# Blocks 12 and 13 of the spectral loop as half-array pairs, and one wait for ScalarE per group

## The chip, the cores and the metric

The kernel runs on one core of a Trainium2 chip. The metric is the device time of one execution in microseconds (us). A profile is one execution recorded instruction by instruction; times in it are counted from its start. The engines named here are TensorE (PE in the rows; its weight loads are PEld), VectorE (DVE), ScalarE (ACT), GpSimd (POOL) and SyncE (SP).

## The reference, cut to what matters

Two transformer-like layers on an image batch of 4 x 56 x 56 tokens with 128 channels. Layer 0 is a 7 x 7 neighbourhood attention and then a spectral filter over the tokens; layer 1 sums over rows and columns of the image and then runs a recurrence over the tokens. The change lies in the spectral filter:

```python
Vf = jnp.fft.rfft(phi, n=n, axis=0)          # 16 filters
Uf_p = jnp.fft.rfft(u, n=n, axis=1)          # the normalized tokens
Uf_m = jnp.fft.rfft(u * sgn3, n=n, axis=1)   # the same with alternating signs
U_plus = jnp.fft.irfft(Vf[None, :, :, None] * Uf_p[:, :, None, :], n=n, axis=1)[:, :sl]
...
out = jnp.einsum('btkd,k,kde->bte', U_plus, s, Mpp)
out = out + jnp.einsum('btkd,k,kde->bte', U_minus, s, Mpm)
```

Filters and channel matrices can be multiplied first: for every frequency there is one 128 x 128 complex matrix G = sum over k of Vf[k] * M[k] that acts on the spectrum of the tokens. The kernel forms these matrices and applies them.

## The kernel before, in words

The tokens are transformed (four interleaved sequences of 784 frequencies each, `LPH` = 4), the spectra go to HBM, and then the spectral loop runs over 49 chunks of 16 frequencies (`CHUNKS`, `CHUNK`). In a chunk c:

- `form(c, s, k)` makes block k of 16 of the matrices: 8 columns e of G (`E_BLOCK`) for all 16 frequencies. For each column, TensorE multiplies the stacked channel matrices `M_st` with the chunk's filters `V_c`. The rows of `M_st` lie twice 54 high, in the upper and the lower half of the array, one half for even and one for odd l. For k < `HALVES` each column is a pair of matmuls, 54 rows by 64 columns, one in each half of the array, which write to two banks (line 766). For k >= `HALVES` it is one matmul over all 118 rows with 128 columns, in which `V_c` holds zeros for the half that does not belong (line 771): 8 matmuls a block instead of 16.
- A block fills two PSUM banks, `bank[LANE[k]]` and `bank[3 + LANE[k]]`. ScalarE copies the first to `G` (line 1028), VectorE the second (line 1351), both in `keep_blocks`. There are three such lanes for blocks 0 to 11, and two are used for 12 to 15.
- `apply(c, s, k)` multiplies the formed matrices of the chunk before with the windows of the spectra, `E` (line 788), into `bank[6 + s]`. ScalarE copies this product to `y_out` (line 1038) and SyncE stores it. In ScalarE's list that copy stands between its copies of block 1 and of block 2 (`if k == 1`, from chunk 2 on).

TensorE's order is written out: in each pass the groups of `GROUPS`, (0, 1, 2), (3, 4, 5), (6, 7, 8), (9, 10, 11), (12, 13), (14, 15), one after the other, first `form` of the group's blocks for chunk c + 1, then `apply` of the same numbers for chunk c. The loop has two bodies (s = 0 and 1) and runs 24 times; the blocks of chunk 0 are formed ahead of it, and the last chunk is applied behind it.

`form` waits until the banks of block k are free: `USED_BEFORE[k]` names the block that used them, k - 3 in the middle (k - 2 for 14 and 15), and `g_kept_a` and `g_kept_v` count the copies of ScalarE and VectorE (lines 760 and 761). Inside the loop the counts are values in registers, for which a register operation stands ahead of the wait where the value is a new one. The same shape, a register operation that carries a wait and a matmul behind it, stands at lines 626 and 627 in the attention, where TensorE waits for VectorE's line 1183 (`qv_kept`) before the scores of line 636.

Of the kernel before, what the change touches and what calls it, by code (L numbers as in the profile page):

```python
# [62 lines left out]
SHIFTS = 2 * LPH - 1  # L63
E_BLOCK = 8
E_BLOCKS = C // E_BLOCK
HALVES = 12
GROUPS = [(0, 1, 2), (3, 4, 5), (6, 7, 8), (9, 10, 11), (12, 13), (14, 15)]
LANE = [k % 3 if k < HALVES else k % 2 for k in range(E_BLOCKS)]
USED_BEFORE = [k - 3 if 3 <= k < 14 else k - 2 if k >= 14 else (k - 2, k - 2, k - 5)[k] for k in range(E_BLOCKS)]
SPLIT_TOP = 4096.0  # L70


# [32 lines left out]
def build(nc, x, qkv_w, qkv_b, rpb, proj_w, proj_b, sigma, phi, M_u, M_plus, M_minus, log_w, gumbel,  # L105
          Wself, Wm, Wk, Wr, Vr, gamma, beta, out):
    with ExitStack() as ctx:
# [436 lines left out]
        def _(pe):  # L544
# [212 lines left out]
            def form(c, s, k):  # L757

                if not (isinstance(c, int) and USED_BEFORE[k] < 0):
                    pe.wait_ge(g_kept_a, E_BLOCKS * c + USED_BEFORE[k] + 1)  # L760
                    pe.wait_ge(g_kept_v, E_BLOCKS * c + USED_BEFORE[k] + 1)
                for x in range(E_BLOCK):
                    if k < HALVES:
                        for par, signal in enumerate((formed_a, formed_v)):
                            rows = slice(64 * par, 64 * par + ROWS)
                            mm = pe.matmul(bank[3 * par + LANE[k]][:, 2 * PART * x:2 * PART * (x + 1)], M_st[rows, E_BLOCK * k + x, :],  # L766
                                           V_c[s][rows, par].rearrange("p l f -> p (l f)"), start=True, stop=True)
                            if x == E_BLOCK - 1:
                                mm.then_inc(signal, 1)
                    else:  # L770
                        mm = pe.matmul(bank[3 * (x // 4) + LANE[k]][:, 4 * PART * (x % 4):4 * PART * (x % 4 + 1)],
                                       M_st[0:64 + ROWS, E_BLOCK * k + x, :],
                                       V_c[s][0:64 + ROWS].rearrange("p a l f -> p (a l f)"), start=True, stop=True)
                        if x % 4 == 3:
                            mm.then_inc(formed_a if x == 3 else formed_v, 1)
# [21 lines left out]
            for k in range(E_BLOCKS):  # L797
                form(0, 0, k)
            with nc.Fori(0, CHUNKS // 2, engines=[mybir.EngineType.PE], hint_back_edge=True,
                         head_slot={mybir.EngineType.PE: 0}) as i:  # L800
                for s in range(2):
                    c = 2 * i + s
                    pe.wait_ge(v_cut_out, c + 2)
                    for group in GROUPS:
                        for k in group:
                            form(c + 1, 1 - s, k)
                        for k in group:
                            apply(c, s, k)
# [90 lines left out]
        def _(act):  # L899
# [120 lines left out]
            def keep_blocks(c, s):  # L1020
# [4 lines left out]
                for k in range(E_BLOCKS):  # L1025
                    act.wait_ge(formed_a, E_BLOCKS * c + k + 1)
                    o, n = (even, E_BLOCK) if k < HALVES else (g, 4)
                    act.copy(o[:, :, E_BLOCK * k:E_BLOCK * k + n],  # L1028
                             bank[LANE[k]][:, :].rearrange("p (e n) -> p n e", e=n)).then_inc(g_kept_a, 1)
                    if k == 1 and not (isinstance(c, int) and c < 2):  # L1030
# [60 lines left out]
        def _(dve):  # L1091
# [4 lines left out]
            def link(ins):  # L1096

                count[0] += 1
                ins.then_inc(dve_set, 1)
                dve.wait_ge(dve_set, count[0])  # L1100
# [180 lines left out]
            def scales():  # L1281
# [5 lines left out]
                link(dve.reciprocal(nrm[:, 10:12], nrm[:, 8:10]))  # L1287
                link(dve.tensor_scalar(nrm[:, 10:12], nrm[:, 10:12], SPLIT_TOP, None, ALU.mult))
                link(dve.tensor_tensor(nrm[0:LPH * K, 12:13], nrm[0:LPH * K, 10:11], ker[:, 1:2], ALU.mult))
                link(dve.tensor_tensor(nrm[:, 13:14], nrm[:, 8:9], nrm[:, 9:10], ALU.mult))  # L1290
                link(dve.tensor_scalar(nrm[:, 16:20], small[:, 48:52], nrm[:, 13:14], SPLIT_TOP ** -2, ALU.mult, ALU.mult))
                for i in range(1, EXPERTS):
# [50 lines left out]
            def keep_blocks(c, s):  # L1343
# [4 lines left out]
                for k in range(E_BLOCKS):  # L1348
                    dve.wait_ge(formed_v, E_BLOCKS * c + k + 1)
                    o, n, at = (odd, E_BLOCK, 0) if k < HALVES else (g, 4, 4)  # L1350
                    dve.tensor_copy(o[:, :, E_BLOCK * k + at:E_BLOCK * k + at + n],  # L1351
                                    bank[3 + LANE[k]][:, :].rearrange("p (e n) -> p n e", e=n)).then_inc(g_kept_v, 1)

# [136 lines left out]
```

## Time and profile before

| | |
|---|---|
| time, 3 runs | 3732.16 us median, 3722.77 to 3735.62 |
| the profiled execution | 3730.22 us, span 3728.4 us |
| TensorE busy | 3287.7 us (88%) |
| ScalarE, VectorE busy | 1568.7 us (42%), 1518.4 us (41%) |
| GpSimd busy | 623.3 us (17%) |
| spectral loop | about 977 to 1645 us of the span |

The last 1680 us of the span are the recurrence, in which TensorE and ScalarE take turns; the change does not touch it. Busy shares are averages over very different stages, so the loop is read by itself: by busy time in a stretch of it, and by the rows of a single chunk. A matmul's duration in a row holds the time until its result is written, so matmuls overlap in the rows; how long a group takes is read from one start to the next. In a row that stands for several instructions, the duration runs from the first start to the last end.

### The profile page before, as it was taken

The page shows a single profiled execution, that of the slowest core. Times are in us where ns is not written, and L with a number is a line of the kernel's source. Part 1 is how long each engine was busy: PE and PEld are TensorE (multiplying, and loading weights), DVE is VectorE, ACT ScalarE, POOL GpSimd, SP SyncE. Part 2 cuts the span into 40 slices and gives each one's busy share as a digit, 9 for nine tenths or more (in the row PEclk, how much of TensorE's full clock was granted, in tenths as well). Part 3 has the DMA queues.
Part 4 walks back from the last instruction along what each step waited for, and adds up shares of the span by engine and source line. Part 5 has one row for each costly group of instructions (what it writes and reads, how often), then busy time and mean ns, then how long its engine had stood idle before and what let it go on. Part 6 is the DMA issues. An engine that isn't in the chain of part 4 may idle for free.

```text
span 3728.4 us, 165852 instructions
## 1 busy us (share of the span) xinstructions
PE 3287.7 (88%) x68813; PEld 1796.9 (48%) x68813; DVE 1518.4 (41%) x3464; ACT 1568.7 (42%) x5664; POOL 623.3 (17%) x754
## 2 busy tenths in 40 slices
PE   5999999987799999978767888888888888888888
PEld 3455555534588888868323333333333333333333
DVE  5767676686677777759884000000000000000000
ACT  3566575632466666632214333333333333333333
POOL 1011010125644444433020000000000000000000
PEclk8999999998799999988988999999999999999999
DMA  5000000035222222244000000000000000000000
GB/s 98 6 19 2 19 2 19 2 123 157 75 41 42 43 42 42 42 111 133 0 0 1 4 4 4 4 4 4 4 4 4 4 4 4 4 4 4 4 4 5
DMA packets 191635, 101.59 MB, mean 27 GB/s; under 512 B 127793, under 2 KB 179445, under 8 KB 189119
## 3 DMA queue, kind: packets, MB, share of 16 engines
q1 hardware_dynamic: 188584, 85.96, 9.8%
q0 software_dynamic: 2896, 13.64, 1.0%
q8 instruction: 89, 1.46, 0.2%
q14 instruction: 66, 0.53, 0.0%
HBM read 56.67 MB, written 42.14 MB: 27 GB/s over the span
## 4 chain that ended last, share of the span: by engine, by line
PE 29%; ACT 15%; issue 6%; DVE 3%; DVEq 0%; ACTq 0%; POOL 0%; POOLq 0%
PE bank L874 24%; ACT WORK L1080 14%; PE bank L580 1%; PE bank L858 1%; PE bank L866 1%; PE bank L595 1%; DVE N L1147 1%; PE bank L851 0%; DVE sums L1405 0%; PE bank L586 0%; DVE sums L1404 0%; DVE X L1421 0%; ACT A L1069 0%; DVE N L1158 0%; PE bank L840 0%
## 5 line engine op out<-in xcount | busy, mean ns | idle before, releaser
L883 PE MATMUL bank<-spread_w 128*32 128x512 f16 x11656 | 1157.4, 377 | 0.0
L874 PEld LDWEIGHTS bank<-WORK,WT 128*32 128x32 f32 x25088 | 494.7, 108 | 1121.2 <-ACT WORK L1080 1118.2
L1080 ACT ACTIVATE WORK<-bank 128x4 f32<-128x4 f32 x3136 | 542.9, 173 | 1156.8 <-PE bank L874 1156.8
L874 PE MATMUL bank<-WORK,WT 128*32 128x4 f32 x25088 | 769.9, 183 | 185.3 <-ACT WORK L1080 10.6
L1451 DVE COPY WORK<-bank 112x128 f32<-112x128 f32 x112 | 32.6, 291 | 1623.2 <-PE bank L866 1623.2
L1351 DVE COPY G<-bank 128x512 f32<-128x512 f32 x784 | 495.8, 684 | 164.3 <-PE bank L766 99.1
L1028 ACT COPY G<-bank 128x512 f32<-128x512 f32 x784 | 418.8, 594 | 231.2 <-PE bank L766 148.8
L788 PE MATMUL bank<-G,E 128*32 128x128 f32 x12544 | 407.8, 277 | 4.1 <-issue 4.0
L883 PEld LDWEIGHTS bank<-spread_w 128*32 128x32 f16 x11656 | 347.6, 99 | 0.0
L538 POOL TENSOR_TENSOR WORK<-X,WORK 128x112 f32<-128x112 f32 x112 | 53.4, 477 | 1758.9 <-ACT WORK L1080 1758.9
L788 PEld LDWEIGHTS bank<-G,E 128*32 128x32 f32 x12544 | 328.9, 110 | 25.3 <-issue 5.3
L766 PE MATMUL bank<-V_c,M_st 54*128 54x64 f16 x9408 | 183.2, 192 | 15.7 <-POOL V_c L481 14.6
L766 PEld LDWEIGHTS bank<-V_c,M_st 54*128 54x128 f16 x9408 | 159.8, 95 | 56.0 <-issue 55.1
L450 POOL TENSOR_TENSOR WORK<-A,unit 128x280 f32<-128x280 f32 x112 | 73.0, 653 | 603.6 <-PE bank L643 390.9
L636 PE MATMUL bank<-A 32*112 32x280 f32 x896 | 164.6, 445 | 6.8
L1226 DVE COPY WORK<-bank 120x448 f32<-120x448 f32 x224 | 130.3, 619 | 65.5 <-PE bank L658 64.3
L953 ACT ACTIVATE WORK<-WORK 112x280 f32<-112x280 f32 x224 | 116.5, 521 | 39.2 <-DVE WORK L1198 39.2
L953 ACT ACTIVATE A<-A,WORK 112x280 f32<-112x280 f32 x224 | 116.4, 521 | 38.5 <-DVE WORK L1198 38.5
L595 PE MATMUL bank<-SIDE,spread_w 128*128 128x448 f32 x224 | 105.6, 600 | 30.3 <-DVE SIDE L1152 28.5
L821 PE MATMUL bank<-untable,y_w 98*128 98x196 f32 x512 | 101.0, 363 | 35.1 <-DVE y_w L1382 34.7
L744 PE MATMUL bank<-table,xt 98*128 98x392 f32 x256 | 100.3, 546 | 33.3 <-DVE halves L1253 33.3
L922 ACT ACTIVATE SIDE<-N 128x448 f32 (+1 forms) x112 | 61.2, 577 | 146.3 <-DVE N L1147 146.1
(209 smaller groups left out, 3532.9 us busy)
## 6 DMA issues: line engine op xcount, KB each, us to landing
u_freq_d<-u_f POOLq DMA_DIRECT2D x16, 784.0 KB, 4.5
u_in<-u_freq_d SPq DMA_DIRECT2D x49, 256.0 KB, 3.0
y_freq_d<-y_out SPq DMA_DIRECT2D x196, 64.0 KB, 1.6
y_in<-y_freq_d SPq DMA_DIRECT2D x16, 784.0 KB
out_dram<-WORK SPq DMA_DIRECT2D x448, 14.0 KB
A<-in_x_dram SPq DMA_DIRECT2D x4, 1568.0 KB, 19.8
x_parked_d<-X SPq DMA_DIRECT2D x4, 1568.0 KB, 5.9
X<-x_parked_d SPq DMA_DIRECT2D x4, 1568.0 KB, 11.2
```

The lines of the kernel that those rows point to most:

```text
L595: pe.matmul(bank[5 + u % 3][:, 0:CH], spread_w[:, u, :], S2[:, 1, :], start=True, stop=True).then_inc(ln_spread, 1)
L636: pe.matmul(bank[i % 3][0:TP, 0:NK], qT[p, t, :], kpad[p, r0:r0 + KR, c0:c0 + KC], start=True, stop=True).then_inc(qk_mm, 1)
L766: mm = pe.matmul(bank[3 * par + LANE[k]][:, 2 * PART * x:2 * PART * (x + 1)], M_st[rows, E_BLOCK * k + x, :], V_c[s][rows, par].rearrange( ...
L788: mm = pe.matmul(bank[6 + s][32 * j:32 * j + 32, g * C:(g + 1) * C], left.rearrange("p m b n -> p (m b n)"), G[s][:, l % 2 * 2 + l // 2, 4 ...
L821: mm = pe.matmul(bank[2 * (n % 2) + h][:, (p % 2) * QUART:(p % 2 + 1) * QUART], y_w[:, n % 2, p, r, c * C:(c + 1) * C], untable[:, c, p, r ...
L874: mm = pe.matmul(bank[s][o:o + C // 4, B * t:B * t + B], WT[:, WV_R, o:o + C // 4], prev, start=False, stop=True, skip_group_check=True)
L883: pe.matmul(bank[6][o:o + C // 4, :], filler[:, o:o + C // 4], filler[:, 0:512], start=True, stop=True, skip_group_check=True)
L953: last = act.activation(logits[s][:, h, :], logits[s][:, h, :], ACT.Exp, bias=aneg[:, 4 * s + h:4 * s + h + 1], accum_out=aden[:, q % 2, t ...
L1028: act.copy(o[:, :, E_BLOCK * k:E_BLOCK * k + n], bank[LANE[k]][:, :].rearrange("p (e n) -> p n e", e=n)).then_inc(g_kept_a, 1)
L1080: act.activation(ys[:, s, B * t:B * t + B], bank[s][:, B * t:B * t + B], ACT.Sigmoid).then_inc(y_ready, 1)
L1226: dve.tensor_copy(probsT[0:120, s, c, :], bank[3 + c][0:120, 0:CH]).then_inc(p_kept_v, 1)
L1351: dve.tensor_copy(o[:, :, E_BLOCK * k + at:E_BLOCK * k + at + n], bank[3 + LANE[k]][:, :].rearrange("p (e n) -> p n e", e=n)).then_inc(g_k ...
```

## The change

Blocks 12 and 13 are formed as pairs, like blocks 0 to 11; 14 and 15 stay full-array blocks. The lanes do not change. And `form` waits for ScalarE only at the first block of a group (and at blocks 0 and 1), there for the last block of the group before, instead of waiting at each block for the one that used its banks. The waits for VectorE stay as they are.

```diff
-HALVES = 12
+HALVES = 14
 GROUPS = [(0, 1, 2), (3, 4, 5), (6, 7, 8), (9, 10, 11), (12, 13), (14, 15)]
-LANE = [k % 3 if k < HALVES else k % 2 for k in range(E_BLOCKS)]
+LANE = [k % 3 if k < 12 else k % 2 for k in range(E_BLOCKS)]
 USED_BEFORE = [k - 3 if 3 <= k < 14 else k - 2 if k >= 14 else (k - 2, k - 2, k - 5)[k] for k in range(E_BLOCKS)]
+USED_AHEAD = {0: -2, 1: -1, **{group[0]: group[0] - 1 for group in GROUPS[1:]}}
...
                 if not (isinstance(c, int) and USED_BEFORE[k] < 0):
-                    pe.wait_ge(g_kept_a, E_BLOCKS * c + USED_BEFORE[k] + 1)
+                    if k in USED_AHEAD:
+                        pe.wait_ge(g_kept_a, E_BLOCKS * c + USED_AHEAD[k] + 1)
                     pe.wait_ge(g_kept_v, E_BLOCKS * c + USED_BEFORE[k] + 1)
```

Line numbers after the change are two higher in this part. TensorE's instructions of the second group, blocks 3 to 5, before (`V_c` and `M_st` are the operands of form, `G` and `E` those of apply; instructions that only wait are not shown, and what they wait for is named at the next row):

```order
L788 MATMUL bank<-G_74,E_76 32x128 x23
L760 REGISTER_ALU
L766 MATMUL bank<-V_c_87,M_st 128x64 [waits g_kept_v,g_kept_a]
L766 MATMUL bank<-V_c_87,M_st 128x64 x15
L760 REGISTER_ALU
L766 MATMUL bank<-V_c_87,M_st 128x64 [waits g_kept_v,g_kept_a]
L766 MATMUL bank<-V_c_87,M_st 128x64 x15
L760 REGISTER_ALU
L766 MATMUL bank<-V_c_87,M_st 128x64 [waits g_kept_v,g_kept_a]
L766 MATMUL bank<-V_c_87,M_st 128x64 x15
L788 MATMUL bank<-G_74,E_76 32x128 x24
```

And the same place after the change:

```order
L790 MATMUL bank<-G_74,E_76 32x128 x23
L762 REGISTER_ALU
L763 REGISTER_ALU [waits g_kept_a]
L768 MATMUL bank<-V_c_87,M_st 128x64 [waits g_kept_v]
L768 MATMUL bank<-V_c_87,M_st 128x64 x15
L763 REGISTER_ALU
L768 MATMUL bank<-V_c_87,M_st 128x64 [waits g_kept_v]
L768 MATMUL bank<-V_c_87,M_st 128x64 x15
L768 MATMUL bank<-V_c_87,M_st 128x64 [waits g_kept_v]
L768 MATMUL bank<-V_c_87,M_st 128x64 x15
L790 MATMUL bank<-G_74,E_76 32x128 x24
```

The wait for ScalarE has moved to a register operation ahead of the group's first matmul; the later two blocks have one wait each, and the third block no register operation. The last two groups, blocks 12 to 15, before:

```order
L760 REGISTER_ALU
L771 MATMUL bank<-V_c_87,M_st 128x128 [waits g_kept_v,g_kept_a]
L771 MATMUL bank<-V_c_87,M_st 128x128 x7
L760 REGISTER_ALU
L771 MATMUL bank<-V_c_87,M_st 128x128 [waits g_kept_v,g_kept_a]
L771 MATMUL bank<-V_c_87,M_st 128x128 x7
L788 MATMUL bank<-G_74,E_76 32x128 x16
```

and after:

```order
L762 REGISTER_ALU
L763 REGISTER_ALU [waits g_kept_a]
L768 MATMUL bank<-V_c_87,M_st 128x64 [waits g_kept_v]
L768 MATMUL bank<-V_c_87,M_st 128x64 x15
L763 REGISTER_ALU
L768 MATMUL bank<-V_c_87,M_st 128x64 [waits g_kept_v]
L768 MATMUL bank<-V_c_87,M_st 128x64 x15
L790 MATMUL bank<-G_74,E_76 32x128 x16
L762 REGISTER_ALU
L763 REGISTER_ALU [waits g_kept_a]
L773 MATMUL bank<-V_c_87,M_st 128x128 [waits g_kept_v]
L773 MATMUL bank<-V_c_87,M_st 128x128 x7
```

The seven rows of before stand twice in it, once for blocks 12 and 13 and once for 14 and 15; after the change the first two blocks have 16 matmuls of 64 columns each instead of 8 of 128.

## Rows read from the trace of the kernel before

**Rows 1.** By stretch: PE, PEld, DVE, ACT, POOL busy us (instructions); granted clock; DMA.

```profile
230.00:330.00 100.00, 92.13 (x835) 52.31 (x836) 65.12 (x267) 55.48 (x183) 10.41 (x16) 1.00 0.05 18
...
1100.00:1200.00 100.00, 100.00 (x3650) 87.76 (x3643) 76.25 (x121) 66.97 (x128) 48.12 (x55) 1.00 0.22 41
```

**Rows 2.** Timeline of TensorE: one chunk, and the next one's first groups.

```profile
start us, us, engine line op out<-in xcount [idle before <-releaser]
...
1406.32 0.87 PE L766 MATMUL bank<-V_c,M_st 54*128 54x64 f16 x48
1407.13 1.52 PE L788 MATMUL bank<-G,E 128*32 128x128 f32 x48
1408.58 0.95 PE L766 MATMUL bank<-V_c,M_st 54*128 54x64 f16 x48
1409.46 1.52 PE L788 MATMUL bank<-G,E 128*32 128x128 f32 x48
1410.91 0.91 PE L766 MATMUL bank<-V_c,M_st 54*128 54x64 f16 x48
1411.75 1.52 PE L788 MATMUL bank<-G,E 128*32 128x128 f32 x48
1413.20 0.91 PE L766 MATMUL bank<-V_c,M_st 54*128 54x64 f16 x48
...
1415.49 1.07 PE L771 MATMUL bank<-V_c,M_st 118*128 118x128 f16 x16
1416.48 1.08 PE L788 MATMUL bank<-G,E 128*32 128x128 f32 x32
1417.50 1.07 PE L771 MATMUL bank<-V_c,M_st 118*128 118x128 f16 x16
...
1419.54 0.93 PE L766 MATMUL bank<-V_c,M_st 54*128 54x64 f16 x48
...
1421.86 0.91 PE L766 MATMUL bank<-V_c,M_st 54*128 54x64 f16 x48
1422.70 1.52 PE L788 MATMUL bank<-G,E 128*32 128x128 f32 x48
```

**Rows 3.** Timeline of ScalarE in the same chunk and the next.

```profile
1406.76 1.07 ACT L1028 COPY G<-bank 128x512 f32<-128x512 f32 x2 [0.94 <-PE bank L766]
...
1407.72 0.60 ACT L1038 COPY y_out<-bank 128x512 f32<-128x512 f32 x1
1408.20 0.62 ACT L1028 COPY G<-bank 128x512 f32<-128x512 f32 x1
...
1411.35 1.56 ACT L1028 COPY G<-bank 128x512 f32<-128x512 f32 x3 [0.77 <-PE bank L766]
...
1421.40 0.62 ACT L1028 COPY G<-bank 128x512 f32<-128x512 f32 x1
```

**Rows 4.** Timeline of the attention, VectorE's line 1183 and TensorE's line 636, twice.

```profile
135.98 0.68 DVE L1183 TENSOR_SCALAR A<-bank,qkvb 128x448 f32<-128x448 f32 x1 [0.82 <-PE bank L623]
...
136.79 0.28 PEld L636 LDWEIGHTS bank<-A 32*112 32x112 f32 x6 [0.48 <-issue]
...
292.86 0.68 DVE L1183 TENSOR_SCALAR A<-bank,qkvb 128x448 f32<-128x448 f32 x1 [0.82 <-PE bank L623]
...
293.67 0.28 PEld L636 LDWEIGHTS bank<-A 32*112 32x112 f32 x6 [0.48 <-issue]
```

**Rows 5.** Timeline of VectorE and GpSimd at the first group of a chunk.

```profile
1406.80 1.89 DVE L1351 COPY G<-bank 128x512 f32<-128x512 f32 x3 [0.54 <-PE bank L766]
...
1419.69 1.04 POOL L498 TENSOR_TENSOR E<-u_in,unit 128x512 f32<-128x512 f32 x1 [2.58 <-PE bank L788]
```

**Rows 6.** Lines 766, 771 and 1038 over the whole kernel: count, duration in ns.

```profile
L766 PE MATMUL bank<-V_c,M_st x9408: 186/190/238, 976.7 to 1625.3; 54*128 54x64 f16 x196
...
L771 PE MATMUL bank<-V_c,M_st x1568: 217/219/314, 983.6 to 1629.8; 118*128 118x128 f16 x196
...
L1038 ACT COPY y_out<-bank x49: 585/604/609, 1008.9 to 1644.5; 128x512 f32<-128x512 f32 x49
```

## What I predict, and how the numbers come out

> **What bounds the kernel now.** I read the busy time by stretch first, then TensorE's rows of one chunk, then ScalarE's and VectorE's rows of the same chunk, and last the rows on how long a release takes. From 1100 to 1200 us, in the middle of the spectral loop, TensorE is busy for the whole stretch at a granted clock of 1.00, VectorE for 76% and ScalarE for 67% of it [rows 1]. So TensorE alone sets the loop's length, and the reader should look at where its time goes in a chunk: six groups, each a form (line 766 or 771) and an apply (line 788), from 1406.32 to 1419.54, 13.22 us [rows 2]. A group of three pair blocks needs 0.81 to 0.88 us for its form and 1.45 us for its apply (1407.13 to 1408.58); a group of two full-array blocks needs 0.99 and 1.02 us (1415.49, 1416.48, 1417.50). Nothing in these rows waits. Line 771 counts 1568 matmuls, that is 49 chunks of 4 blocks of 8, and y_out has 49 copies [rows 6]; the loop on TensorE forms 48 chunks (the first is formed ahead of it), and of those 47 carry a y_out copy in ScalarE's list.
>
> **The change part by part.**
>
> Blocks 12 and 13 become pairs. 48 pair matmuls start within 0.87 less 0.19 us (the last one's own duration, rows 6), so one follows the other by 14.5 ns, and a block of 16 takes 0.23 us. The first group's form runs 0.81 us from its first matmul to the apply [rows 2]; one block fewer is 0.58 us, where the full-array form of this group takes 0.99. That is 0.41 us less per chunk, on the engine that bounds: 48 x 0.41 = 19.7 us.
>
> One rule of the Trainium skill speaks against this part: "TensorEngine Tiling (Array Packing)", section Instruction Overhead, says that a matmul has some 60 cycles of its own, so that one of 60 columns or fewer costs no less, and that a dimension which is already small should not be split. Here 128 columns are split into 64; by that page (60 cycles of 2.4 GHz, 25 ns, an estimate) 16 matmuls would need 0.40 us and the sum would lose some 15 us of its gain. The rows above show 14.5 ns between starts, and the measurement decides.
>
> The first ScalarE wait of a group. Block 3 waited for ScalarE's copy of block 0, and now waits for that of block 2; the same holds for 6, 9 and 12. ScalarE's list has the y_out copy between its copies of blocks 1 and 2. Its four copies of the first group therefore start at 1406.76, 1407.24 (the pair's second), 1407.72 and 1408.20, and the last one ends at 1408.82 [rows 3]. Form 3 starts today at 1408.58, before that end. So here a wait is added that binds. What it costs beyond the copy's end is read where an instruction of the same shape stands, a register operation that carries the wait and then a matmul: VectorE's operation ends at 135.98 + 0.68 = 136.66 and the weight load starts at 136.79; 293.54 and 293.67 the second time [rows 4], 0.13 us each. New start: 1408.82 + 0.13 = 1408.95, or 0.37 us later. In the next chunk it is 1421.40 + 0.62 + 0.13 = 1422.15 against 1421.86, 0.29 us. The two kinds of chunk alternate (two bodies in the loop), so 0.33 us on average, 47 times: 15.5 us. Behind the waiting instruction stand all of TensorE's later matmuls; who waits for these are the two copying engines, which are idle then. The form cannot start before the copy's end, so the least is 0.20 us (9.4 us in all); with two releases behind each other instead of one it is 0.46 us (21.6 us).
>
> At the heads of groups 6, 9 and 12 the same wait is hidden. ScalarE's three copies of blocks 6 to 8 end at 1411.35 + 1.56 = 1412.91, and form 9 starts at 1413.20 [rows 2, 3]: 0.29 us, less the 0.03 us by which the form shortens (next part), against a release of 0.13. The cover is the apply of 1.45 us; if the release took 0.4 us, each of the three would cost 0.14 us.
>
> At block 14 the cover gets thin. The new wait is on block 13. With pairs its group lasts 0.58 + 1.02 = 1.60 us. ScalarE's two copies end 0.44 + 1.07 = 1.51 us after the group's start (as 1406.76 + 1.07 after 1406.32). With the release 1.64: a new stall of 0.04 us, 48 times, 1.9 us; at the ends as above nothing, and 0.17 us (8.2 us). VectorE is not late there: its copies of a group's three blocks run 1.89 us from 0.48 us after the start [rows 5], some 0.6 us a block, so that of block 12 ends about 1.2 us after the start, before form 14, and that of block 13 about 1.8 us after it, when block 15 is due at 1.64 + 0.45.
>
> The waits that go. In groups 3 to 5, 6 to 8 and 9 to 11 each later block waits for one semaphore instead of two, and the last one needs no register operation for its value either. Today these forms take 0.84 us (1410.91, 1422.70 less 1421.86) or 0.88 (1408.58), whereas the first group, one of whose two later blocks has no register operation, takes 0.81 [rows 2]. Having no more to do than that group, they should come to 0.81: 0.03 + 0.03 + about 0.05 us, 48 x 0.11 = 5.3 us. If the waits there cost nothing, the gain is 0. In the groups of full-array blocks I give nothing: their matmuls follow at the rate of 128 columns with the waits in place.
>
> Other work. GpSimd waits 2.58 us per chunk for TensorE before it writes the windows [rows 5], so a chunk that is 0.1 us shorter leaves it, and the loads behind it, out of the path. The prologue ahead of the loop and the stages before and after are untouched.
>
> Sum: -19.7 + 15.5 + 1.9 - 5.3 = -7.6 us. The profiled execution took 3730.2 us (span 3728.4); that is 1.9 us under the median of 3732.2 us, so I take the difference to the median: 3724.6 us. With the short ends of both stalls -19.7 + 9.4 - 5.3 = -15.6; with the long ends and no gain from the waits -19.7 + 21.6 + 8.2 = +10.1. The two edits thus almost cancel: what the pair blocks save is handed back at the head of the second group.
>
> **The rivals.**
>
> The whole gain comes: block 3's wait is hidden after all, because ScalarE is ahead by more than this chunk shows. Then -19.7 - 5.3 = -25 us, 3707 us. Against it: ScalarE starts only when block 0 is formed and its four copies follow each other without a gap [rows 3], in both kinds of chunk.
>
> Slower, since a wait ahead of the group stops TensorE's instruction stream, and the release costs more in this loop than at line 627, as 48 matmuls have to be handed over again behind it. Place: the heads of all five groups. At a release of 0.13 + x each of the stalls at 3 and 14 grows by x, and from x = 0.13 on the three hidden ones appear. At 0.4 us: 0.60 + 0.31 + 3 x 0.14 - 0.41 - 0.11 = 0.81 us, +39 us, 3771 us. It decides (slower by over 0.3%, 11 us) from a release of about 0.29 us: 0.49 + 0.20 + 0.09 - 0.52 = 0.26 us a chunk, +12 us. For it: the wait now stands in front of the whole group, and nothing in the loop of before shows such a stop. Against: the two rows at 136 and 293 us agree to 0.01 us.
>
> The clock. TensorE would be idle for about 0.37 of 13.1 us, and a lower granted clock would cost much more than that: even 5 chunks at half the clock, which would need about twice their 13 us, are +65 us on the forecast, 3790 us. Against: from 230 to 330 us TensorE is busy for 92% only, at a granted clock of 1.00 [rows 1].
>
> No gain from the split: the two halves of a pair run one behind the other at blocks 12 and 13. Line 771's 16 matmuls of 128 columns start within 1.07 less 0.22 us [rows 2, 6], 57 ns apart; 64 columns would be 28 ns, and 16 of them 0.45 us, a block as long as today's. Block 14's stall then vanishes too: 15.5 - 5.3 = +10.2 us, 3742 us. Against it stand the 14.5 ns of all the pair blocks. The rule of the Trainium skill named above ends near this case.
>
> The change does not fully do what its words say: blocks 0 and 1 both still wait for ScalarE, as the order of instructions shows; that costs nothing new, as ScalarE is long done with 14 and 15 there.
>
> **How the numbers follow.** A measurement of this kernel tells a change of about 0.3% (11 us) from none. Forecast 0.74 (own range 3717 to 3742), whole gain 0.13, dear release 0.07, clock 0.04, no gain from the split 0.02. Of the forecast's 0.74 some 0.14 lies beyond -11 us, where the stalls are short and the waits' gain is whole, and 0.01 beyond +11. Faster: 0.13 + 0.14 = 0.27. Slower: 0.07 + 0.04 + 0.01 = 0.12. Within: 0.61. The range 3713 to 3741 leaves out the whole gain and the two dear cases.
>
> **What would show it.** In the changed kernel's rows: a group of 32 pair matmuls at blocks 12 and 13 with 0.58 us to its apply; before form 3, and there only, a gap on TensorE of about 0.3 us that ends 0.13 us after ScalarE's copy behind y_out; a gap of a few hundredths before form 14; three-block forms of 0.81 us; a chunk of about 13.05 us; a granted clock of 1.00. It is wrong if form 3 starts without a gap, if gaps stand at forms 6, 9 and 12, or if the pair group takes much over 0.6 us.

## The result, and the profile after

The changed kernel takes 3723.6 us (median of 20 runs, 3718.3 to 3733.7) where the kernel before takes 3732.3 us (20 runs beside it, 3722.8 to 3739.4). The ratio is 0.998 with a 95% interval of 0.9974 to 0.9987: a gain of 7.5 us, 4.9 to 9.7. The forecast was 3724.6 us, a gain of 7.6 us, inside the 0.3% within which I called it the same.

The profiled execution has a span of 3725.3 us against 3728.4. TensorE in one chunk of the changed kernel, and in the first two groups of the next (timeline; columns as in [rows 2]):

```profile
1407.36 0.87 PE L768 MATMUL bank<-V_c,M_st 54*128 54x64 f16 x48
1408.16 1.52 PE L790 MATMUL bank<-G,E 128*32 128x128 f32 x48
1409.98 0.88 PE L768 MATMUL bank<-V_c,M_st 54*128 54x64 f16 x48 [0.30 <-ACT G L1030]
1410.79 1.52 PE L790 MATMUL bank<-G,E 128*32 128x128 f32 x48
1412.24 0.87 PE L768 MATMUL bank<-V_c,M_st 54*128 54x64 f16 x48
1413.04 1.52 PE L790 MATMUL bank<-G,E 128*32 128x128 f32 x48
1414.49 0.87 PE L768 MATMUL bank<-V_c,M_st 54*128 54x64 f16 x48
1415.30 1.52 PE L790 MATMUL bank<-G,E 128*32 128x128 f32 x48
1416.75 0.64 PE L768 MATMUL bank<-V_c,M_st 54*128 54x64 f16 x32
1417.32 1.08 PE L790 MATMUL bank<-G,E 128*32 128x128 f32 x32
1418.39 1.06 PE L773 MATMUL bank<-V_c,M_st 118*128 118x128 f16 x16
...
1420.43 0.88 PE L768 MATMUL bank<-V_c,M_st 54*128 54x64 f16 x48
1421.24 1.52 PE L790 MATMUL bank<-G,E 128*32 128x128 f32 x48
1423.04 0.88 PE L768 MATMUL bank<-V_c,M_st 54*128 54x64 f16 x48 [0.28 <-ACT G L1030]
```

The chunk is 13.07 us long (1407.36 to 1420.43), 13.22 before [rows 2]. Against [rows 2] the reader sees four things. The group of blocks 12 and 13 has 32 pair matmuls and 0.57 us to its apply instead of 0.99. The forms of three blocks take 0.81 us. Before block 3 there is now a gap, put down to ScalarE: the apply ahead of it, 1.45 us long, is over at 1409.61, and the form starts at 1409.98. And the apply before block 14 lasts 1.07 us, not 1.02. ScalarE in the same chunk (timeline):

```profile
1407.80 1.08 ACT L1030 COPY G<-bank 128x512 f32<-128x512 f32 x2 [0.94 <-PE bank L768]
1408.76 0.60 ACT L1040 COPY y_out<-bank 128x512 f32<-128x512 f32 x1
1409.24 0.62 ACT L1030 COPY G<-bank 128x512 f32<-128x512 f32 x1
```

The copy of block 2 ends at 1409.86, behind the y_out copy, and form 3 follows 0.12 us later. The stretch that answers to the second of [rows 1]: TensorE is no longer busy throughout, and its granted clock is still 1.00.

```profile
1100.00:1200.00 100.00, 97.95 (x3800) 85.10 (x3796) 77.68 (x124) 67.99 (x132) 46.66 (x53) 1.00 0.22 41
```

### The profile page after: what moved, and what is told of

The parts are those of the page before. It is cut to its first block, busy times and chain, and to the rows that moved or that the text cites. A ratio compares the mean times of both kernels' runs of the same rounds, so it can differ in the third digit from the quotient of the medians.

```text
span 3725.3 us, 166788 instructions
## 1 busy us (share of the span) xinstructions
PE 3268.4 (88%) x69597; PEld 1774.8 (48%) x69597; DVE 1520.9 (41%) x3464; ACT 1570.6 (42%) x5664; POOL 622.9 (17%) x754
## 3 DMA queue, kind: packets, MB, share of 16 engines
q8 instruction: 89, 1.46, 0.2%
## 4 chain that ended last, share of the span: by engine, by line
PE 29%; ACT 15%; issue 6%; DVE 3%; DVEq 0%; ACTq 0%; POOL 0%; POOLq 0%
PE bank L876 24%; ACT WORK L1082 14%; PE bank L581 1%; PE bank L868 1%; PE bank L860 1%; PE bank L596 1%; DVE N L1149 1%; PE bank L853 0%; DVE sums L1407 0%; PE bank L587 0%; DVE sums L1406 0%; DVE X L1423 0%; PE bank L823 0%; ACT A L1071 0%; DVE N L1160 0%
## 5 line engine op out<-in xcount | busy, mean ns | idle before, releaser
L768 PE MATMUL bank<-V_c,M_st 54*128 54x64 f16 x10976 | 206.4, 192 | 30.3 <-ACT G L1030 17.1
L768 PEld LDWEIGHTS bank<-V_c,M_st 54*128 54x128 f16 x10976 | 177.8, 96 | 82.8 <-issue 51.8
```

## The experiments

Eleven kernels, each timed in rounds against the kernel before. The first four take the change apart. Its two parts, alone:

**The split alone** (against the changed kernel: the old waits are back).

```diff
-                    if k in USED_AHEAD:
-                        pe.wait_ge(g_kept_a, E_BLOCKS * c + USED_AHEAD[k] + 1)
+                    pe.wait_ge(g_kept_a, E_BLOCKS * c + USED_BEFORE[k] + 1)
```

> Blocks 12 and 13 as pairs, but the waits for ScalarE at every block, as in the kernel before. If the prediction's terms are right (the split gives 0.41 us a chunk, the group wait at block 3 takes 0.33 back, the waits that go give 0.11), this kernel has the first term alone: 48 x 0.41 = 19.7 us less than before, about 3713 us, a ratio near 0.995, and it is faster than the changed kernel by some 11 us. Rival: the gain of the changed kernel comes from the removed waits and the split is hidden behind the copies; then this kernel takes the time of before, about 3732 us.

Measured: 3951.6 us, ratio 1.0592 (1.0572 to 1.0611). Neither theory: 221 us slower than before. TensorE in its loop (timeline, pieces of one pass):

```profile
1399.89 0.97 PE L767 MATMUL bank<-V_c,M_st 54*128 54x64 f16 x48 [3.55 <-issue]
1400.79 2.79 PE L789 MATMUL bank<-G,E 128*32 128x128 f32 x48
...
1406.86 0.41 PE L789 MATMUL bank<-G,E 128*32 128x128 f32 x5
1407.77 1.50 PE L789 MATMUL bank<-G,E 128*32 128x128 f32 x43 [0.50 <-issue]
...
1418.97 0.52 PE L767 MATMUL bank<-V_c,M_st 54*128 54x64 f16 x24
1420.69 0.63 PE L767 MATMUL bank<-V_c,M_st 54*128 54x64 f16 x24 [1.20 <-issue]
```

The gaps are put down to no semaphore ("issue"), and two of the three stand inside a run of matmuls that wait for nothing: after 5 of 48 apply matmuls, and after 24 of 48 form matmuls. The longest is ahead of the first form of a pass, and the apply behind it needs 2.79 us for what takes 1.52 elsewhere. By stretch (columns as in [rows 1]) the granted clock of that apply is 0.50, the lower of its two levels; over 100 us of the loop TensorE is busy for 82% at a mean granted clock of 0.95:

```profile
1400.79:1403.60 2.81, 2.81 (x55) 2.26 (x54) 1.45 (x3) 1.58 (x4) 0.00 (x0) 0.50 0.15 36
1100.00:1200.00 100.00, 81.81 (x2713) 67.94 (x2709) 55.83 (x89) 48.93 (x94) 33.46 (x38) 0.95 0.17 32
```

The queue of instructions (third part of the page: packets, MB, share), first in the changed kernel, then in this one:

```profile
q8 instruction: 89, 1.46, 0.2%
```

```profile
q8 instruction: 296, 4.85, 0.5%
```

207 packets more of some 16 KB, 9 for each of the 23 times that the loop goes back. Between 1100 and 1600 us, inside the loop, this queue moves nothing in the changed kernel, and here:

```profile
q8 instruction: 123, 2.02, 1.7%
```

So a new theory: the loop has become too long to stay loaded. Counted in the built programs, a matmul as two (its weight load and itself), TensorE's loop has 1478 instructions before, 1516 in the changed kernel (32 matmuls more, 28 waits of their own less, 2 register operations more) and 1542 here. The lengths that the experiments below go by are of this kind.

The traces count more, and theirs is the count that the gaps follow. Each apply matmul of the program stands in the trace as two, with a weight load each: in the row below, 12544 in 49 chunks are 256 a chunk, where the program has 16 blocks of 8.

```profile
L790 PE MATMUL bank<-G,E 128*32 128x128 f32 x12544 | 406.6, 276 | 5.3 <-issue 5.3
```

That makes 512 instructions more in a pass of two chunks, and a branch hint at the loop's head, which the count above leaves out, is one more. A pass as recorded thus has 1991 instructions before, 2029 in the changed kernel and 2055 here. In the pass shown, the matmuls that come late (at 1407.77, 1420.69 and five others) have 512, 768, 1024, 1280, 1536, 1792 and 2048 of its recorded instructions ahead of them. So every such gap stands at a multiple of 256, and 2055 instructions lie in 9 stretches of 256, as many as there are packets at each way back.

**The group-wise wait alone**: blocks 12 and 13 stay full-array blocks.

```diff
-HALVES = 14
+HALVES = 12
```

> Full-array blocks 12 to 15 as before, with the group-wise wait for ScalarE. By the terms: +15.5 us at block 3 and -5.3 us from the waits that go, nothing at block 14 (its cover is 0.5 us with full-array blocks); +10 us, about 3742 us, ratio 1.003, and in its rows a gap of about 0.3 us before block 3 and no other. Rival: the group-wise wait gives the gain; then about 3724 us.

Measured: 3740.5 us, ratio 1.0023 (1.0012 to 1.0033), +8.6 us; forecast by the terms +10. The gap is where it should be, and alone:

```profile
1413.03 1.52 PE L790 MATMUL bank<-G,E 128*32 128x128 f32 x48
1414.85 0.88 PE L768 MATMUL bank<-V_c,M_st 54*128 54x64 f16 x48 [0.30 <-ACT G L1030]
```

**The same, with the y_out copy behind ScalarE's copy of block 2.**

```diff
-HALVES = 14
+HALVES = 12
...
-                    if k == 1 and not (isinstance(c, int) and c < 2):
+                    if k == 2 and not (isinstance(c, int) and c < 2):
                         keep_product(c - 2, s)
```

> Full-array blocks 12 to 15, the group-wise wait, and ScalarE's y_out copy moved behind its copy of block 2. Block 2 is then copied 0.48 us earlier, about 2.0 us after the group's start, 0.25 us before form 3 is due, against a release of 0.13. If the order of ScalarE's copies makes the stall, no gap is left at block 3 and only the gain of the removed waits shows: -5.3 us, about 3727 us, some 15 us less than with the copy in its old place. Rival: the stall has another cause, such as the wait standing ahead of the group, and stays: about 3742 us.

Measured: 3721.9 us, ratio 0.9971 (0.9958 to 0.9985), 10.8 us less than before. The gap is gone:

```profile
1404.67 1.52 PE L790 MATMUL bank<-G,E 128*32 128x128 f32 x48
1406.12 0.87 PE L768 MATMUL bank<-V_c,M_st 54*128 54x64 f16 x48
```

So the order of ScalarE's copies makes the stall: the two runs differ by 0.0052, 19 us. And the waits that go are worth more than I had put down, 10.8 us (5.6 to 15.7) where the forecast was 5.3; by the length of its chunks it is 7.6 us (the table behind the experiments).

**The changed kernel with the y_out copy behind block 2** (the second half of the diff above, on the changed kernel).

> The changed kernel with ScalarE's y_out copy moved behind its copy of block 2. By the terms the stall at block 3 goes and the one of 0.05 us at block 14 stays: -19.7 - 5.3 + 2 = -23 us against before, about 3709 us, ratio 0.994, some 15 us less than the changed kernel. Rival: the copy is late in its new place, for the store or for what waits behind it; then no gain over the changed kernel's 3724 us.

Measured: 3705.4 us, ratio 0.9931 (0.9914 to 0.9948), 25.7 us less than before and 18 less than the changed kernel. ScalarE and TensorE at the first groups (timelines; form 3 starts when the apply is over, at 1404.76):

```profile
1402.93 1.56 ACT L1030 COPY G<-bank 128x512 f32<-128x512 f32 x3 [0.96 <-PE bank L768]
1404.37 0.62 ACT L1040 COPY y_out<-bank 128x512 f32<-128x512 f32 x1
```

```profile
1403.31 1.52 PE L790 MATMUL bank<-G,E 128*32 128x128 f32 x48
1404.76 0.88 PE L768 MATMUL bank<-V_c,M_st 54*128 54x64 f16 x48
```

The next four ask why the split alone was slow: the loop's length, or the waits of pair blocks.

**The changed kernel with 13 satisfied waits more in each body** (in `apply`; each pair of waits adds one instruction ahead of a matmul that had none; loop 1542).

```diff
+                        if r == 1 and j == 2 and 1 <= k <= 13 and not (isinstance(c, int)):
+                            pe.wait_ge(consts, 1)
+                            pe.wait_ge(w_loaded, 16 * 9)
```

> The changed kernel with 13 instructions more in each of the loop's two bodies on TensorE, which only wait for two semaphores that were reached long before. That makes its loop 1542 instructions long (weight loads counted), as long as that of the run with the split alone, against 1516 in the changed kernel and 1478 before. Theory: the split alone was slow since its loop no longer stays loaded, as its instruction queue moved 4.85 MB instead of 1.46 MB; then this one is as slow, about 3950 us, with some 300 packets in that queue and gaps on TensorE that no semaphore ends. Rival: the per-block waits for ScalarE were slow in themselves; then this kernel keeps the 3724 us of the changed one, or at most 13 x 0.05 us a chunk more, 3755 us.

Measured: 3955.3 us, ratio 1.0604 (1.0588 to 1.0621), 296 packets and 4.85 MB in the instruction queue. **With 6 of them**, at blocks 1, 4, 7, 10, 12 and 14 (loop 1528):

> The same with 6 instructions more in each body, a loop of 1528. Theory of the loop's length: the step lies between 1516 and 1542; this run says on which side of 1528. Either about 3724 us with 89 packets in the instruction queue, or about 3950 with some 300, nothing between. Rival, the waits cost by their number: 3724 plus up to 14 us.

Measured: 3722.3 us, ratio 0.9983 (0.9974 to 0.9992), 89 packets: the time of the changed kernel. Seven instructions a body apart, the two differ by 233 us.

**The kernel before with 32 of them** (the same lines with `if j == 2 and not (isinstance(c, int))`; loop 1542, nothing of the change in it).

> The kernel before, with none of the change, and 32 such instructions more in each body, a loop of 1542. Theory of the loop's length: about 3950 us and some 300 packets in the instruction queue, though nothing of the split is in it. Rival, pairs with per-block waits are slow in themselves: about 3732 us, or up to 32 x 0.05 us a chunk more, 3809 us, with 89 packets.

Measured: 3989.7 us, ratio 1.0695 (1.0678 to 1.0711), 296 packets. Its rows at the end of a pass:

```profile
1406.79 1.08 PE L791 MATMUL bank<-G,E 128*32 128x128 f32 x32
1411.42 1.09 PE L766 MATMUL bank<-V_c,M_st 54*128 54x64 f16 x48 [3.55 <-issue]
1412.44 2.79 PE L791 MATMUL bank<-G,E 128*32 128x128 f32 x48
```

The same gap of 3.55 us and the same slow apply as with the split alone. So it is the loop's length, with pairs and without.

**The old waits from block 12 on** in the changed kernel (loop 1522).

```diff
-                    if k in USED_AHEAD:
-                        pe.wait_ge(g_kept_a, E_BLOCKS * c + USED_AHEAD[k] + 1)
+                    if k in USED_AHEAD or k >= 12:
+                        pe.wait_ge(g_kept_a, E_BLOCKS * c + (USED_BEFORE if k >= 12 else USED_AHEAD)[k] + 1)
```

> The changed kernel with the old per-block waits for ScalarE at blocks 12 to 15 (block 14 then waits for block 12, not 13) and the group-wise wait at 3, 6 and 9; a loop of 1522. Theory of the loop's length, if 1522 is below the step: fast; the gap of 0.05 us before block 14 goes, about 0.04 us may come back for the additional waits between pair blocks, so 3721 to 3724 us. Rival: per-block waits at the pairs 12 and 13 make the split alone slow; then near 3950 us.

Measured: 3716.9 us, ratio 0.9962 (0.9949 to 0.9976). Pairs with per-block waits are not slow in a loop of 1522, so that rival falls. The run is some 7 us below the changed kernel where I had expected 0 to 3; the intervals (0.9949 to 0.9976, 0.9974 to 0.9987) leave room for the 3, and the lengths of the chunks (same table) give 2.8.

The last three: the border, and what is best.

**Both stalls taken away**: the changed kernel with the y_out copy behind block 2 and the old waits from block 12 on (both diffs above; loop 1522).

> The changed kernel with both stalls taken away: the y_out copy behind ScalarE's copy of block 2, and block 14 waiting for block 12 (per-block waits from block 12 on); a loop of 1522 instructions. By the terms: the split 0.41 to 0.43 us and the removed waits 0.11 to 0.16 us a chunk, nothing given back, 48 x 0.56 = 27 us less than before, about 3703 us, ratio 0.993, some 3 us less than with the first stall alone removed. Rival: the group-wise wait costs something beside the two stalls; then no more than the 0.9931 of that run.

Measured: 3703.6 us, ratio 0.9922 (0.9909 to 0.9936), 29 us less than before: the fastest here. Its chunk (timeline) has no gap, and the form of block 14 follows the pairs' apply after 1.01 us:

```profile
1402.31 0.88 PE L768 MATMUL bank<-V_c,M_st 54*128 54x64 f16 x48
...
1411.33 0.64 PE L768 MATMUL bank<-V_c,M_st 54*128 54x64 f16 x32
1411.90 1.08 PE L790 MATMUL bank<-G,E 128*32 128x128 f32 x32
1412.91 1.07 PE L773 MATMUL bank<-V_c,M_st 118*128 118x128 f16 x16
...
1414.92 0.87 PE L768 MATMUL bank<-V_c,M_st 54*128 54x64 f16 x48
```

12.61 us from one first group to the next, against 13.22.

**Fifteen pair blocks**, with the waits thinned out to a loop of 1536.

```diff
-HALVES = 14
+HALVES = 15
...
+COPIED_V = {0: -2, 1: -1, 3: 1, 5: 2, 6: 4, 8: 5, 9: 7, 11: 8, 12: 10, 14: 12, 15: 13}
...
-                    pe.wait_ge(g_kept_v, E_BLOCKS * c + USED_BEFORE[k] + 1)
+                    if k in COPIED_V:
+                        pe.wait_ge(g_kept_v, E_BLOCKS * c + COPIED_V[k] + 1)
...
                 if k == 0:
-                    pe.wait_ge(g_kept_a, E_BLOCKS * (c + 1))
-                    pe.wait_ge(g_kept_v, E_BLOCKS * (c + 1))
+                    if isinstance(c, int):
+                        pe.wait_ge(g_kept_a, E_BLOCKS * (c + 1))
+                        pe.wait_ge(g_kept_v, E_BLOCKS * (c + 1))
...
-                    if k == 1 and not (isinstance(c, int) and c < 2):
+                    if k == 2 and not (isinstance(c, int) and c < 2):
```

> Fifteen blocks as pairs, the y_out copy behind block 2, and waits thinned out so that the loop has 1536 instructions (each third block's wait for VectorE covers the second's, and waits that others imply are left out). If 1536 is still below the step: the split of block 14 gives half of what 12 and 13 give together, 0.21 us a chunk, 10 us more than the run with the y_out copy moved: about 3695 us, ratio 0.990. If 1536 is beyond the step: near 3920 us with some 300 packets in the instruction queue. Rival, the step has nothing to do with the loop's length: 3695 us whatever the other padded run shows.

Measured: 3945.0 us, ratio 1.0572 (1.0557 to 1.0586), 296 packets. 1536 is too long, and what a fifteenth pair block gives in a loop that stays loaded is not known.

**The changed kernel with 11 satisfied waits a body** (as above with `1 <= k <= 11`; loop 1538).

> The changed kernel with 11 satisfied waits more in each body, a loop of 1538 instructions. Theory of the loop's length: it narrows the step, which lies between 1528 and 1542; at 3724 us with 89 packets it is above 1538, at about 3950 us with some 300 below.

Measured: 3954.5 us, ratio 1.0595 (1.0574 to 1.0616), 296 packets. The longest loop that stays loaded has between 1528 and 1535 instructions as the program has them, 2041 to 2048 as the trace records them (513 more in each).

## Why the prediction came out, and where it was wrong

The total came out within 1 us, and the two large terms cancel as forecast; two steps were wrong or short. The lengths of the chunks, free of what varies outside the loop, give each term by itself. They are read from the timelines of TensorE, from the start of the first apply of chunk 10 (chunks counted from 0) to that of chunk 46:

| kernel | from, to (us) | one of 36 chunks (us) |
|---|---|---|
| before | 1129.78, 1605.40 | 13.212 |
| changed | 1134.14, 1603.94 | 13.050 |
| group-wise wait alone | 1131.23, 1614.35 | 13.420 |
| the same, y_out copy behind block 2 | 1130.55, 1600.50 | 13.054 |
| changed, y_out copy behind block 2 | 1124.20, 1580.92 | 12.687 |
| changed, old waits from block 12 on | 1124.74, 1592.43 | 12.991 |
| both stalls taken away | 1125.31, 1579.91 | 12.628 |

The split is 0.426 us a chunk (forecast 0.41), the stall at block 3 0.366 and 0.363 (0.33), the stall at block 14 0.059 both times (0.04), the waits that go 0.158 (0.11). The two stalls together cost 2.5 us more than forecast and the two gains came to 3.0 us more; that these misses cancel to within 1 us was luck.

**The split** ("48 x 0.41 = 19.7 us"). Its size holds: 0.99 to 0.57 us in the rows, 0.42 a chunk, 20 us; and in whole time the fastest kernel lies 0.0049, 18 us, below the one with the group-wise waits and no split, both without a stall at block 3. What failed is its standing as a term by itself. I counted the added matmuls by their time and not by their number: 32 more in the loop, 64 instructions with their weight loads. Without the 28 waiting instructions that the other part takes out the loop is 1542 long (2055 as recorded), and the split costs 221 us instead of giving 20. That the changed kernel stays at 1516 (2029), below the border, was luck of the forecast; no rival in it had this place or this price. A row of before could have raised the question: TensorE's queue moved 1.46 MB of instructions in the whole kernel. With 256 instructions to a packet of 16 KB, 24 passes of 1991 would be some 3.1 MB (an estimate), so the loop was being held.

The Trainium skill, "Runtime: NRT & Kernel Launch", section Instruction fetch mechanics, says that instructions come in blocks of 16 KiB (256 instructions), that TensorE's store holds 128 KiB (2048 instructions), and that a taken branch to a target outside the current window of two pages has to wait for a fetch. The first two agree with this case: packets of 16 KB (4.85 MB over 296), gaps 256 recorded instructions apart, and a border between 2041, held, and 2049, not held. The window of two pages does not: a loop of 2041 recorded instructions, eight such blocks, went back without a packet, and the measurement decides.

**The stall at block 3** (0.33 us a chunk, 15.5 us). Rows after: 1409.98 less 1409.61 is 0.37 us, and 1423.04 less 1421.24 + 1.45 is 0.35. That is 17 us, as by the table (0.366 and 0.363, 47 times); the whole times of the two pairs of runs with the y_out copy in its two places differ by 18 and 19. The release was 0.12 us, as the attention's rows had it [rows 4]; the small rest is in the second kind of chunk, where the first group's form got shorter and left more of the copy uncovered.

**The waits that go** (5.3 us) were put too low: 7.6 us by the table, in the run that has them without a stall or a split, and 10.8 by its whole time, with 5.6 as the lower end of its interval. The forms of three blocks came to 0.81 us as forecast. What I left out is the first group in every second chunk, which has one wait less as well. Before, it takes 0.87 us from 1419.54 [rows 2] to its apply, a row not shown ahead:

```profile
1420.41 1.52 PE L788 MATMUL bank<-G,E 128*32 128x128 f32 x48
```

and after 0.81 (1420.43 to 1421.24). That is 0.06 us in every second chunk, 1.4 us, which in the changed kernel the larger stall takes back again. I had read only the faster of the two kinds of chunk as the price of that group. The other groups give 0.13 us a chunk where I had put 0.11.

**The stall at block 14** (0.04 us) is 0.05 us in the rows (1.07 against 1.02), 0.059 a chunk and 2.8 us by the table; the run without it is 0.0009, 3 us, below its neighbour, within the intervals. **The hidden waits** at blocks 6, 9 and 12 stayed hidden: no gap stands before these forms. **The clock** stayed at 1.00 with TensorE busy for 98%.

Of the rivals, the whole gain fell with the first gap in the rows, and the experiment that moves the y_out copy shows what it would have been: 25.7 us, forecast 25. The dear release and the clock fell with 0.12 us and 1.00, the split without gain with 0.57 us. But the mechanism of the clock rival is real one step further: in the loops that are too long, after a gap of 3.55 us, the next apply runs at the lower level (0.50).

## What to carry to other kernels

Before adding instructions to a loop that runs from loaded code, count them as the trace records them (weight loads too, and twice a matmul that stands there twice), and look at the instruction queue's packets: here a loop went from held to fetched by eight instructions, and every cheap wait counted. When waits are joined, the joined one binds at the latest of the events it covers; look for what else stands in the releasing engine's list ahead of that event (here a product copy between two of the three), since moving that one copy gave 18 us, more than twice what the change itself gave.

## What the runs showed of the hardware

A loop of TensorE of 2041 recorded instructions (1528 in the program) ran with 89 packets in the instruction queue for the whole kernel, and loops of 2049, 2051 and 2055 (1536, 1538 and 1542) with 296: 9 more at each way back. Two kernels, each with its loop made too long, took 230 to 260 us more (3955 against 3724, 3990 against 3730), about 10 us in each of 24 passes. The gaps come at the way back (3.55 us) and several times inside a pass (0.2 to 1.2 us with the split alone), in front of matmuls that wait for nothing, in the pass counted at multiples of 256 recorded instructions, and the longest is followed by work at the lower granted clock (0.50). Where between 2041 and 2049 the border lies was not measured.
